# Moving six scatters from the end of a routing stage into the experts' stage that follows

### Which function is being tuned?

```python
xn = _layernorm(x, axis=-1)                      # (4, 1024, 128)
s = _L1_attn_ref(xn, ...)                        # linear attention
g = _silu(_L1_ffn_ref(xn, ...))                  # the experts
x = x + s * g

def _L1_ffn_ref(hidden_states, wg, w1, w3, w2):  # E = 8, I = 256, H = 128
    router_logits = x @ wg.T
    probs = jax.nn.softmax(router_logits, axis=-1)
    topk_w, topk_idx = jax.lax.top_k(probs, 2)
    topk_w = topk_w / jnp.sum(topk_w, axis=-1, keepdims=True)
    expert_w = jnp.sum(jax.nn.one_hot(topk_idx, E) * topk_w[..., None], axis=1)
    h1 = jnp.einsum('th,eih->tei', x, w1)
    h3 = jnp.einsum('th,eih->tei', x, w3)
    y = jnp.einsum('tei,ehi->teh', jax.nn.silu(h1) * h3, w2)
    return jnp.einsum('te,teh->th', expert_w, y)
```

### What does the change do?

The six scatters of the last sequence's first three tiles are taken out of GpSimd's program at the end of the linear stage, with the waits ahead of them. In the experts' stage, GpSimd issues them ahead of all its other scatters and sends, two after each wait for VectorE's product `a_made[j]` of tile j = 0, 1, 2 of the first body.

```diff
@@ linear_phase, gpsimd
             pool.wait_ge(row_marked, 2)
             run(pool, turn)
 
-            pool.wait_ge(row_copied, 16 * BATCH)
-            pool.wait_ge(index_made, BATCH)
-            pool.sem_inc(scatter_go, 1)
-            scatter_rows(pool, m, [(t, c) for t in range(FIRST * TB, FIRST * TB + SOON) for c in range(2)], m.rows_scattered)
             pool.wait_ge(scattered, 16 * 2 * FIRST * TB)
@@ expert_phase, gpsimd
             nc.gpsimd.iota(spare, pattern=[[P, BODY]], base=0, channel_multiplier=1).then_inc(spare_made, 1)
 
             later = [(t, c) for t in range(FIRST * TB + SOON, TILES) for c in range(2)]
+            for j in range(SOON):
+                pool.wait_ge(a_made[j], 1)
+                scatter_rows(pool, m, [(FIRST * TB + j, c) for c in range(2)], m.rows_scattered)
             for b in range(EARLY):
                 for i in range(2):
                     n = 2 * b + i
```

### What did one profiled run look like?

One profiled execution on the slowest core, in us unless ns is written; L12 is line 12 of the kernel. 1 busy time (PEld: TensorE's weight loads), 2 busy tenths in 40 slices (PEclk: granted clock), 3 DMA queues, 4 the chain that ended last, 5 costly groups with the idle time before them and its releaser, 6 DMA issues. The chain is left out here.

```text
span 757.8 us, 15139 instructions
## 1 busy us (share of the span) xinstructions
PE 632.4 (83%) x4547; PEld 340.1 (45%) x4548; DVE 566.8 (75%) x1461; ACT 483.4 (64%) x848; POOL 333.5 (44%) x489
## 2 busy tenths in 40 slices
PE   4577666999999999999999997877974988999970
PEld 2455552333333333333333346665753554556640
DVE  3999996779798888888797778883755555566687
ACT  2277875999998999989898982441432343444441
POOL 0243354444343434344444434074745366555551
PEclk9799986999999999999999999996978899999995
DMA  7000001003444445555556005011211222222465
GB/s 198 15 28 16 26 1 56 1 1 84 95 91 92 80 85 105 105 105 105 105 105 106 3 1 195 28 47 61 74 33 57 53 71 67 74 73 66 118 169 163
DMA packets 76263, 56.03 MB, mean 74 GB/s; under 512 B 6528, under 2 KB 70848, under 8 KB 75968
## 3 DMA queue, kind: packets, MB, share of 16 engines
q1 hardware_dynamic: 70688, 46.01, 27.1%
q0 software_dynamic: 4352, 8.99, 3.6%
q10 hardware_dynamic: 1184, 0.56, 0.3%
HBM read 15.36 MB, written 28.65 MB: 58 GB/s over the span
## 5 line engine op out<-in xcount | busy, mean ns | idle before, releaser
L784 ACT ACTIVATE attend_prob<-attend_ring 128x1024 f32<-128x1024 f32 (+1 forms) x320 | 280.0, 951 | 17.6 <-PE attend_ring L930 15.6
L728 POOL TENSOR_SCALAR_AFFINE_SELECT attend_prob<-attend_prob 128x256 f32<-128x256 f32 x256 | 118.0, 485 | 142.6 <-ACT attend_prob L784 142.1
L950 PE MATMUL attend_ps_o<-attend_prob,attend_v_slot 128*32 128x512 f32 (+3 forms) x1536 | 157.8, 499 | 0.0
L1791 POOL DMA_INDIRECT expert_outputs<-expert_y_out,expert_goal_now x72 | 69.7, 967 | 62.4 <-DVE expert_y_out L1844 33.2
L930 PE MATMUL attend_ring<-attend_qk_slot 32*128 32x512 f16 (+3 forms) x672 | 80.1, 329 | 8.1 <-ACT attend_prob L784 6.3
L1956 PE MATMUL expert_ps_h<-w,expert_x_t 128*128 x144 | 81.8, 651 | 0.6 <-ACT expert_x_t L1894 0.6
L1024 POOL DMA_INDIRECT slots<-rows,slot_index x64 | 64.3, 1005 | 35.4 <-issue 19.5
L1914 ACT ACTIVATE expert_tanh<-expert_ps_h 128x256 f32<-128x256 f32 x72 | 27.6, 384 | 78.0 <-PE expert_ps_h L1956 48.1
L930 PEld LDWEIGHTS attend_ring<-attend_qk_slot 32*128 32x128 f16 x672 | 22.4, 91 | 106.7 <-ACT attend_prob L784 37.6
L1822 DVE SCALAR_TENSOR_TENSOR expert_silu<-expert_tanh,expert_ps_h 128x256 f32<-128x256 f32 x72 | 30.3, 421 | 49.5 <-ACT expert_tanh L1914 36.6
L950 PEld LDWEIGHTS attend_ps_o<-attend_prob,attend_v_slot 128*32 128x32 f32 x1536 | 33.8, 108 | 45.5 <-issue 38.0
(11 more groups left out here) (279 smaller groups left out, 1250.3 us busy)
## 6 DMA issues: line engine op xcount, KB each, us to landing
slots<-attend_zeros SPq DMA_DIRECT2D x24, 715.0 KB, 9.4
attend_qk_slot<-qk_parts SPq DMA_DIRECT2D x14, 512.0 KB
x_pairs<-slots SPq DMA_DIRECT2D x72, 65.0 KB
expert_y_in<-expert_outputs SPq DMA_DIRECT2D x8, 512.0 KB
xn_all<-project_xn SPq DMA_DIRECT2D x8, 256.0 KB, 2.3
w<-w_laid SPq DMA_DIRECT2D x1, 2048.0 KB, 7.7
rows<-rows SPq DMA_DIRECT2D x4, 512.0 KB
out<-expert_result SPq DMA_DIRECT2D x8, 256.0 KB, 3.3
```

The costliest lines, as they stand in the source:

```text
L728: ins = nc.gpsimd.affine_select(out=edge, in_=edge, compare_op=ALU.is_ge, fill=0.0, base=0, pattern=[[0, 2], [1, P]], channel_multiplier=-1)
L784: nc.scalar.activation(probs(k, pair)[:, :, 0:width], scores[:, :, 0:width], ACT.Exp, scale=HD ** -0.5).then_inc(exp_made[u][pair], 1)
L950: ins = nc.tensor.matmul(ps_o[RB * s:RB * (s + 1), off:QC], v4[slot][:, j, s], probs(k, s // 2)[:, s % 2, at:at + cols], start=j == 0, sto ...
L1791: pool.indirect_dma_start(m.outputs, bass.IndirectOffsetOnAxis(goal_now[i][:, j:j + 1], 0), y_out[i][:, j * P:(j + 1) * P], None).then_inc ...
```

### What were the times without the change?

| | |
|---|---|
| time, median of 3 | 761.31 us (759.85 to 763.26) |
| profiled execution, its own time | 759.49 us |
| its span in the profile | 757.8 us, mean TensorE clock 0.938 |
| TensorE matmul, share of the span | 83% |
| VectorE / ScalarE / GpSimd | 75% / 64% / 44% |
| sends of the experts (L1791) | 72, 967 ns each, 62.4 us idle before them |
| scatters (L1024) | 64, 1005 ns each, 35.4 us idle before them |

### Did it help?

New time over old: 1.0048, so close to no change.

| | before | after |
|---|---|---|
| time, median of 18 | 761.5 us | 764.92 us |
| ratio, 95% interval | 1 | 1.0048 (1.0033 to 1.0063) |
| profiled execution, its own time | 759.49 us | 766.09 us |
| its span, TensorE clock | 757.8 us, 0.938 | 764.4 us, 0.932 |

The change makes the kernel 3.7 us slower (0.0048 x 761.5). The two profiled executions lie further apart, 6.6 us, than the medians; terms read from the traces are to be taken with that in mind. One execution of the 18 after the change took 1906 us; it stands in the median, which it hardly moves, and not in the ratio.

The account below looks back on a forecast made before the run. Two chains, ScalarE's last copy and SyncE's loads, end the linear stage; TensorE paces the experts' stage, GpSimd nearly full. +1.2 - 0.5 = about +0.7 us gave 762.0 us, range 758.5 to 766.5.

Parts of the forecast that it names:

- a loss of 1.2 us less a gain of 0.5 us: Sum over both stages: +1.2 us in the experts' stage, -0.5 us at the linear stage's end, about +0.7 us.
- The freed end of the linear stage gains 0 to 1 us: Linear stage's end: taking the six scatters away only thins DMA traffic under the loads, for 0 to 1 us of gain.
- The two chains that end the stage: Linear stage's end: ScalarE's last copy, ending at 583.94 us, and SyncE's expert loads from 575.29 us; scatters on neither.
- The rival named for the other side: Linear stage's end: code or descriptor traffic under the scatters delays both chains by 4 us; 757 us; over 0.5% faster 0.12.
- the main line: Whole kernel: small gain at the linear stage's end, small stall in the experts' stage; 762.0 us, within 0.5% 0.66.
- GpSimd's third send starts at 603.1 us, 3.8 us late: Experts' stage: six scatters at 1.26 us each from 590.67 us push the third send from 599.28 to near 603.1 us.
- VectorE then stalls 0 to 2.3 us because it overwrites an output buffer whose send hasn't landed: Experts' stage: overwriting at 605.39 us leaves 2.3 us for landing, against at most 4.6 us for a scatter.
- The crossing to the second half of the bodies, where loads wait for all scatters: Experts' stage, the opposite tail: slack thinned at this crossing, giving 766 us; slower by over 0.5% had chance 0.22.
- Passed on once, since GpSimd gains a little in each body: Experts' stage: the stall of 0 to 2.3 us reaches TensorE once, not in every body.

### Why was the prediction right in its range and wrong in its reasons?

The forecast was 762.0 us, 758.5 to 766.5, most likely within 0.5% of the kernel before. It came out at 764.92 us, 0.48% slower. The main cause: the six indirect transfers, which GpSimd now issues back to back in the middle of the first body of the experts' stage, make ScalarE and VectorE wait; that costs 7.0 us against a kernel without the six (ratio 1.0048 over 0.9956), of which the freed end of the linear stage gives back 3.3 us (0.9956 against before). The forecast's sum was a loss of 1.2 us less a gain of 0.5 us. The loss was 5.8 us larger and the gain 2.8 us larger, and the two errors cancel in part: that the time fell into the range is luck to that extent.

**"The freed end of the linear stage gains 0 to 1 us."** Right in where it looked, too small. The two chains that end the stage were named rightly, ScalarE's last copy and SyncE's loads. The prediction took the scatters to be on neither, and yet leaving the six out gains 3.3 us in timed runs. SyncE's six loads were issued in 7.62 us before and in 5.87 us after the change. In the two profiled executions ScalarE's wait of 4.4 us is gone as well, and the stage starts 2.7 us earlier. That the six made ScalarE wait there is not shown: with the six at this place and again in the experts' stage, its copy followed TensorE without such a wait. The rival named for the other side, that something under the scatters delays both chains, was nearer than the main line, but it put the gain at 4 us and had no loss behind it.

**"GpSimd's third send starts at 603.1 us, 3.8 us late."** The six scatters took their 1.26 us each, as forecast. The send started at 602.19 us in a stage that began 2.7 us sooner, so 5.6 us later in the stage than before, and for the last 2.15 us GpSimd waited for VectorE's output: the send was held up by the very loss that it was to explain.

**"VectorE then stalls 0 to 2.3 us because it overwrites an output buffer whose send hasn't landed."** This is the step that failed. VectorE overwrote that buffer at 610.08 us without idling. The loss had come before, in tiles 1 to 5 (the second to the sixth), where no send is waited for at all: VectorE's output of tile 5 came 25.2 us into the stage instead of 17.8. ScalarE idled 5.12 us before a tanh whose operand had been ready for 4.3 us. With GpSimd kept busy at the same place by writes to a scratch tile, its first send 13.6 us into the stage against 14.5 us after the change, tiles 0 to 5 lost nothing; with six scatters of 16 rows of 32 B they lost 6.2 us. So neither GpSimd's time nor the bytes or rows make the first body's loss, but something that comes with each indirect transfer.

**The clock, which the prediction left out.** The waits leave TensorE idle, and its granted clock falls. By windows of 6 us from the stage's start, first before and then after the change, the third and fourth window of each (columns: window, its length, busy us of PE, PEld, DVE, ACT, POOL, granted clock, DMA share, GB/s):

```profile
598.01:604.01 6.00, 6.00 (x30) 3.54 (x29) 3.81 (x14) 2.59 (x10) 3.52 (x6) 1.00 0.25 69
604.01:610.01 6.00, 4.34 (x22) 2.49 (x20) 2.46 (x8) 2.14 (x8) 3.83 (x5) 1.00 0.27 76
```

```profile
595.28:601.28 6.00, 2.43 (x9) 1.16 (x9) 1.50 (x5) 0.95 (x4) 3.31 (x5) 0.86 0.21 62
601.28:607.28 6.00, 5.63 (x18) 3.81 (x19) 2.63 (x8) 1.90 (x9) 3.12 (x5) 0.57 0.14 43
```

After the change TensorE is busy 2.43 of 6 us in the third, and in the fourth the clock is 0.57, near the lower of its two levels (0.5 is 1.2 GHz): 5.63 us of work for 18 matmuls, where before 6.00 us gave 30. The waits are thus paid a second time. All four kernels that send the six between VectorE's first products are 6.1 to 6.3 us late at the third tile, against the kernel without them. Three of them had a clock of 0.50 to 0.57 in this fourth window and are 8.0 to 8.6 us late at the sixth tile. The fourth, the one with 16 rows of 32 B, had its low clock a window sooner, under the wait (0.73, then 0.98), and is 6.2 us late.

**"The crossing to the second half of the bodies, where loads wait for all scatters"**, the tail at 766 us: it didn't come. From tile 32 on, the change runs 6.4 us behind the kernel before, with no step at tile 36, the first that needs all rows.

**"Passed on once, since GpSimd gains a little in each body."** Nearly right for this change: from tile 5 to 31 only 1.7 us more were lost. It doesn't hold in general: with the six spread over the first five bodies instead, behind the sends, nothing was lost up to tile 5 and 11.8 us by tile 31, and the kernel was 1.34% slower than before.

What is behind the waits isn't settled. They have no fixed place behind GpSimd's run of scatters. ScalarE's long wait ends 2.3 us after the last of them has started after the change (at 598.11 us for 595.81 us) and with the six sent from the stage's start (593.25 for 590.99 us), but 4.4 us after it with 16 rows of 32 B, and 0.5 us before it with the six in both places; VectorE's shorter wait after the change, which ended at 595.27 us, fell into the run. Shorter ones of the kind occur in the kernel before too: VectorE waited 1.66 us for `remote` before its output at 609.69 us, and ScalarE's tanh started 0.04 us behind it. Loading of code would fit, since the operands are there. The Trainium skill (Runtime: NRT & Kernel Launch, "Instruction fetch mechanics") says that each engine refills its instructions in blocks of 16 KiB by a DMA queue of its own. The page of the profile agrees in size: 19 packets of 0.31 MB together on the instruction queue q8, 16 KB each; the 20 of the other one, q14, are 8 KB each. But the one packet of q8 that the trace records in the first body after the change lies between 591 and 592 us, ahead of the waits. In all nine kernels, with and without the waits, one lies at this place, 7 to 9.4 us into the stage. So the link isn't shown, and no run here made it visible. GpSimd's work in issuing a transfer and the 32 packets that each of the six moved, even with 16 rows of 32 B, weren't told apart either.

### What carries over to other kernels?

An engine's idle time is not the whole price of moving its work: indirect transfers that GpSimd issues back to back slowed engines that neither fed them nor read them, and neither their bytes nor their rows mattered, while the moment did. How it goes with their number in a row wasn't tried, and sixteen spread between the sends were worse than six together. Before moving such work past a barrier, look in the trace for waits that end in "remote" near runs of it, in both places. They are a hint and no price: here such waits came and went at the end of the linear stage between kernels that do the same there. The price comes from timed runs, with the work left out, and with its engine kept equally busy by something harmless: those two part what leaving the old place gains, what the engine's time costs in the new one, and what the transfers cost there.

### What did the runs show of the hardware?

- Indirect transfers by GpSimd of 128 rows of 520 B, 128 rows of 32 B and 16 rows of 32 B took it 0.96, 0.96 and 0.84 us each, and six of them in the first body cost much the same (ratios 1.0048, 1.0062, 1.0047). Each of the six moved 32 packets, in the smallest form too (4352 packets on GpSimd's DMA queue, 4160 with the six left out).
- In the first body, ScalarE and VectorE waited up to 6.80 and 4.97 us with all that they read long made, in the kernels with such a run. When GpSimd wrote SBUF for nearly as long (6.9 us for 7.6), the first six tiles lost nothing.
- The cost hangs on the moment: the same six cost 0.61% less when they started 0.7 us instead of 4.9 us into the stage (ratios 0.9987 and 1.0048).
- TensorE's granted clock over 6 us was 0.57 right behind a window in which it was busy 2.43 of 6 us, and 18 matmuls took it 5.63 us there, where 30 took 6.00 us at a clock of 1.00.
- In the linear stage ScalarE waited 6.92 us for `remote` before its last `linear_qk_square`, under the scatters of the third sequence, in the kernel in which GpSimd writes a scratch tile later on; after the change, with the same scatters at this place, that wait was 0.40 us and for TensorE.
